# Around the seam to the expert slots: seven instead of ten table rows on ScalarE, one lower part moved from GpSimd to VectorE, small operations ahead of the subtractions, constant products on TensorE

### Which function is being tuned?

```python
scores = maximum(layernorm(x) @ gate_W + gate_b, EPS)       # 2048 nodes, 512 features, 8 experts
p = softmax(scores); topk_mask = one_hot(top_k(p, 2)).sum(-2) > 0
w = maximum(p, 0.1); w = w / (sum of the chosen two)
comb = where(topk_mask, w, 0)
y = einsum('bsd,edf->bsef', x_norm, expert_W) + expert_b
out = einsum('bsef,bse->bsf', y, comb) / 2;  x = x + out
```

### What does the change do?

Constants and the engine that makes the fifth lower part: `LO_EARLY` is 4, and `early_lo(4)` goes from GpSimd to VectorE, which then cuts experts 4 to 7. `ACT_ROWS` goes from ten rows to seven. `targets()` and `cut_lo(4)` stand ahead of slot 0, and `cut_lo(5)`, `cut_lo(6)` and `cut_lo(7)` inside slots 0, 1 and 2; the weights' steps move one slot later. TensorE gets products on constants, whose results nobody reads: 6 of 512 columns ahead of the last tile's transposes, then 12, 22 and 6 of 256 columns.

```diff
--- before.py
+++ after.py
@@ -66,6 +66,7 @@
 EDGE = 64.0
 RH = 8
 EARLY = 5
+LO_EARLY = 4
 DVE_EARLY = (0, 1, 2)
 
 
@@ -818,8 +819,6 @@
                             deviation(c, slice(0, TC))
                     deviation(NC - 1, slice(0, 2))
                     deviation(NC - 1, slice(2, TC))
-                    pool.wait_ge(xn2_s, NC * TC - 2)
-                    early_lo(4)
 
                 @block.scalar
                 def _(act):
@@ -1236,6 +1235,10 @@
                     def turn_norm(c):
                         if c + 1 < NC:
                             pe.wait_ge(e_lo, (c + 2) * KF)
+                        else:
+                            pe.wait_ge(x2_s, c * TC + 1)
+                            for _ in range(6):
+                                pe.matmul(p_m[:, 0, :], pick[:, 0, :], b4_rows[:], start=True, stop=True)
                         for i in range(TC):
                             if c < NC - 1:
                                 pe.wait_ge(xn2_s, c * TC + i + 1)
@@ -1392,7 +1395,7 @@
             AT_SEL, AT_PR, AT_REST, AT_Q, AT_SLOT, AT_TO, AT_STORES = 1, 3, 20, 21, 25, 31, 51
 
 
-            ACT_ROWS = tuple(range(2, 32, 3))
+            ACT_ROWS = tuple(range(2, 30, 4))
             DVE_ROWS = tuple(i for i in range(2 * NT) if i not in ACT_ROWS)
             ROW_ORDER = tuple(range(2 * NT))
 
@@ -1492,7 +1495,10 @@
                         dve.wait_ge(sc_step, steps[0])
 
                     def cut_lo(e):
-                        dve.wait_ge(ewhi_s, e - EARLY + 1)
+                        if e < EARLY:
+                            dve.wait_ge(ewhi_a_s, EARLY)
+                        else:
+                            dve.wait_ge(ewhi_s, e - EARLY + 1)
                         dve.tensor_tensor(ew_lo[:, e], ew_raw[:, e], ew_hi[:, e].bitcast(F32), ALU.subtract).then_inc(ewlo_s, 1)
 
                     dve.sem_inc(y_s, XR)
@@ -1543,10 +1549,8 @@
                     begun = col[:].rearrange("p a t -> p (a t)")[:, 0:NS]
                     step(dve.tensor_reduce(begun, cmp_s, AX.X, ALU.add))
                     step(dve.tensor_scalar(slot_e[:], begun, -1.0, None, ALU.add))
-                    step(dve.tensor_scalar(need[:], begun, -float(EARLY), 1.0, ALU.add, ALU.max))
+                    step(dve.tensor_scalar(need[:], begun, -float(LO_EARLY), 1.0, ALU.add, ALU.max))
                     assert steps[0] == AT_SLOT
-                    cut_lo(EARLY)
-                    cut_lo(EARLY + 1)
 
                     def targets():
 
@@ -1610,19 +1614,21 @@
 
                     def beside(s):
 
+                        if s < E - LO_EARLY - 1:
+                            cut_lo(LO_EARLY + 1 + s)
                         if s == 0:
-                            cut_lo(EARLY + 2)
-                            targets()
                             dve.wait_ge(eb_in, 16 * E)
-                        elif s == 1:
+                        elif s == 2:
                             shares()
-                        elif s == 2:
+                        elif s == 3:
                             normal()
-                        elif s == 3:
+                        elif s == 4:
                             by_pick()
-                        elif s == 4:
+                        elif s == 5:
                             stored()
 
+                    targets()
+                    cut_lo(LO_EARLY)
                     lo(0, 0)
                     slot_tiles(dve, body, first=2)
                     for t in range(NT):
@@ -1644,6 +1650,13 @@
                         mm = pe.matmul(counts[:, t + 1:, :], prefix_sb[:, 1, :], sel_bf[:, t:t + 1, :].broadcast_to([P, NT - t, E]),
                                        start=False, stop=(t == NT - 1), skip_group_check=True)
                     mm.then_inc(prefix_done, 1)
+
+                    def idle_products(count):
+
+                        for _ in range(count):
+                            pe.matmul(p_y[:, XR - 1, 0:2 * P], prefix_sb[:, 0, :], prefix_sb[:].rearrange("p a c -> p (a c)"), start=True, stop=True)
+
+                    idle_products(12)
                     pe.wait_ge(sc_step, AT_Q)
                     later = [i for i in ROW_ORDER if i >= NT]
                     for n, i in enumerate(ROW_ORDER):
@@ -1655,6 +1668,7 @@
                             pe.matmul(node_later, one_r[:, i, :], own_q[:, i, :], start=(i == later[0]), stop=(i == later[-1]), skip_group_check=True)
                         mm = pe.matmul(node_any, one_r[:, i, :], own_q[:, i, :], start=(n == 0), stop=(n == 2 * NT - 1), skip_group_check=True)
                     mm.then_inc(node_done, 1)
+                    idle_products(22)
 
                     def turn(k, r):
                         pe.wait_ge(xg_in[r], k * 16 + 16)
@@ -1665,12 +1679,14 @@
                     def body(s, k, r, last):
                         if not last:
                             turn(k + (r + 1) // XR, (r + 1) % XR)
+                        if isinstance(s, int) and s == 0:
+                            idle_products(6)
                         e = pe.value_load(slot_e[0:1, bass.ds(s, 1)], min_val=0, max_val=E - 1)
-                        if isinstance(s, int) and s < XR:
-                            pe.wait_ge(ewlo_s, pe.value_load(need[0:1, s:s + 1], min_val=1, max_val=E - EARLY))
+                        if isinstance(s, int) and s <= XR:
+                            pe.wait_ge(ewlo_s, pe.value_load(need[0:1, s:s + 1], min_val=1, max_val=E - LO_EARLY))
                             pe.sem_inc(carried, 1)
-                        elif isinstance(s, int) and s == XR:
-                            pe.wait_ge(ewlo_s, E - EARLY)
+                        elif isinstance(s, int) and s == XR + 1:
+                            pe.wait_ge(ewlo_s, E - LO_EARLY)
                         pe.wait_ge(xtlo_s, s + 1)
                         pe.wait_ge(y_s, s + 1)
                         for f in range(KF):
@@ -1683,7 +1699,7 @@
 
                     turn(0, 0)
                     pe.wait_ge(sc_step, AT_SLOT)
-                    pe.wait_ge(ewlo_a_s, EARLY)
+                    pe.wait_ge(ewlo_a_s, LO_EARLY)
                     slot_tiles(pe, body, first=2)
     return nc
```

### What does the profiler show before the change?

How to read it: one execution, slowest core, us unless ns; L and a number is a source line. 1 busy time by engine, 2 the same in 40 slices (tenths; PEclk the granted TensorE clock), 3 DMA queues, 4 the chain that set the end, 5 groups by cost and what they waited for, 6 DMA issues and landing times. The chain is left out here.

```text
span 751.5 us, 14890 instructions
## 1 busy us (share of the span) xinstructions
PE 677.4 (90%) x5734; PEld 597.0 (79%) x5735; DVE 594.0 (79%) x956; ACT 461.4 (61%) x776; POOL 215.3 (29%) x204
## 2 busy tenths in 40 slices
PE   8797889999999999999999999799983599999940
PEld 6585749999999999999999999577752488888830
DVE  6969898888889999999989998778879663334466
ACT  4636589888889889888988983655566211111100
POOL 2220001212213322232321332123341356666520
PEclk9999999999999999999999999899996599999985
DMA  9500003111011111011020004961013145444499
GB/s 316 202 1 0 1 6 98 55 58 54 32 58 41 45 58 58 29 58 58 3 66 3 2 1 169 346 224 57 24 67 135 43 154 171 165 167 165 156 373 367
DMA packets 37022, 76.77 MB, mean 102 GB/s; under 512 B 4129, under 2 KB 5409, under 8 KB 36961
## 3 DMA queue, kind: packets, MB, share of 16 engines
q1 hardware_dynamic: 30720, 55.47, 20.9%
q0 software_dynamic: 6240, 20.45, 8.2%
HBM read 57.30 MB, written 18.61 MB: 101 GB/s over the span
## 5 line engine op out<-in xcount | busy, mean ns | idle before, releaser
L893 ACT ACTIVATE sg<-p_s,d_bias 128x512 fp8e4<-128x512 f32 x504 | 294.4, 742 | 41.1 <-PE p_s L1168 41.1
L1301 PE MATMUL p_acc<-uv,m 128*128 128x195 bf16 x2048 | 257.4, 248 | 0.2 <-DVE m L955 0.2
L1295 PE MATMUL p_acc<-uv,sg 128*128 128x195 bf16 x2048 | 257.3, 248 | 0.2 <-DVE sg L950 0.2
L1295 PEld LDWEIGHTS p_acc<-uv,sg 128*128 128x128 fp8e4 x2048 | 180.5, 98 | 4.5 <-DVE sg L950 0.6
L1301 PEld LDWEIGHTS p_acc<-uv,m 128*128 128x128 fp8e4 x2048 | 180.2, 97 | 0.6 <-DVE m L955 0.4
L786 POOL TENSOR_TENSOR sums<-sums,scale 128x520 f32<-128x520 f32 x32 | 45.0, 1408 | 321.4 <-DVE sums L966 321.4
L950 DVE SCALAR_TENSOR_TENSOR sg<-sg,adj 128x512 uint32<-128x512 uint32 x128 | 113.6, 888 | 2.3 <-ACT sg L893 1.3
L955 DVE TENSOR_TENSOR m<-sg,adj 128x512 uint32<-128x512 uint32 x128 | 103.2, 807 | 4.4
L1480 ACT ACTIVATE xt_hi<-p_t 128x512 fp32r<-128x512 f32 x39 | 23.3, 598 | 108.9 <-PE p_t L1662 108.9
L966 DVE TENSOR_REDUCE sums<-p_acc 128x130 f32<-128x390 f32 x128 | 69.2, 561 | 25.1 <-PE p_acc L1301 19.4
L1575 DVE TENSOR_TENSOR ring<-p_y,eb_bc 128x512 f32<-128x512 f32 x39 | 27.0, 691 | 70.9 <-issue 42.2
(11 more groups left out here) (268 smaller groups left out, 956.7 us busy)
## 6 DMA issues: line engine op xcount, KB each, us to landing
adj_in<-in_adj_t SPq DMA_DIRECT2D x28, 512.0 KB, 3.7
ew_raw<-in_expert_w SPq DMA_DIRECT2D x8, 1024.0 KB, 14.3
x<-in_x SPq DMA_DIRECT2D x4, 1024.0 KB, 8.4
xn_d<-num SPq DMA_DIRECT2D x4, 1024.0 KB, 4.4
back<-yn_d SPq DMA_DIRECT2D x4, 1024.0 KB, 11.5
back<-yn_d SPq DMA_DIRECT2D x8, 512.0 KB, 9.3
out_x<-x SPq DMA_DIRECT2D x16, 256.0 KB, 5.1
xs<-in_x SPq DMA_DIRECT2D x3, 1024.0 KB, 10.4
```

Source lines behind the costliest of these rows:

```text
L893: act.activation(sg[:, half % RH, g % GH, j, :], p_s[:, n % 2, :], ACT.Sign, bias=d_bias[:, t, h:h + 1], saturate=False).then_inc(sign_don ...
L1295: pe.matmul(p_acc[:, i, DXX // 2:DXX], sg[:, ring, g, j, here], uv[:, first + j, h, 1].rearrange("p k d -> p (k d)"), start=(first + j == ...
L1301: mm = pe.matmul(p_acc[:, i, 0:DXX // 2], m1[:, ring, g, j, here], uv[:, first + j, h, 0].rearrange("p k d -> p (k d)"), start=False, stop ...
```

### What were the times without the change?

| | us |
|---|---|
| median of 3 runs | 755.05 (754.02 to 757.59) |
| the profiled execution's own time | 753.34 |
| its span in the trace | 751.5 |
| TensorE busy | 677.4 (90%) |
| VectorE busy | 594.0 (79%) |
| ScalarE busy | 461.4 (61%) |
| GpSimd busy | 215.3 (29%) |

### What happened to the run time?

The edit hardly moved the run time (-0.46%).

| | before | changed |
|---|---|---|
| median of 11 runs, us | 755.23 (754.02 to 757.59) | 752.02 (749.40 to 756.00) |
| ratio, 95% interval | | 0.9954 (0.9937 to 0.9972) |
| profiled execution, own time, us | 753.34 | 756.00 |
| its span in the trace, us | 751.5 | 754.2 |
| TensorE busy, us | 677.4 | 687.7 |

A forecast was written before the change was run, and what follows sets the result against it. VectorE was taken to set the pace at the seam, TensorE from slot 7 on. Wait 1.2, row table 1.4 and slots 1.0 sum to 3.6 us less, 751.4 us; range 749.0 to 754.8.

The forecast's parts named there:

- The wait for GpSimd: End of the choice of experts: moving the lower part to VectorE frees about 1.5 us, of which some 1.2 should count.
- The rows: Row table: with seven rows on ScalarE and 25 on VectorE, it comes 1.4 us sooner.
- The first slot: Start of slot 0: with small target operations beside the gathers, it begins some 1.7 us sooner against the row table.
- The clock: Slot 0: constant products lift the clock from 0.50; twelve products fall from 0.43 to 0.23 us, some 2.3 us less.
- Most of it eaten by subtractions in the slots: Slots 0 to 2: three 2.28 us subtractions make VectorE need about 4.5, 4.5 and 6 us; only 1.0 us remains gained.
- The sum: Whole kernel: 1.2 + 1.4 + 1.0 = 3.6 us less, 751.4 us.
- the way to be slower: Slots 0 and 1 stay at low clock (about 4.6 us), transfers stretch 1 us in three slots: 4 us more, 759 us.

### Why was the prediction right, and which step of it failed?

The main cause of the measured gain, 752.02 us against 755.23: the path over the seam, from the end of the last layer to the bias of the eighth expert slot, got 4.2 us shorter in the traces (72.67 to 68.43 us), 1.7 by an operation that no longer waits for GpSimd, 1.5 by a table that ScalarE no longer ends, and 1.0 in the slots, where two larger effects cancel.

What each part of the change is worth in the end is another split, read by adding them one after the other. The seven rows and the new order (targets ahead of the subtractions) alone took 1.55 and 1.07 us off the path, to 70.05 us, and the kernel took 752.46 us: that is most of the gain. The products on constants, added to them, took off 1.45 us more (750.86 us). The lower part moved to VectorE, added last, gave the 1.67 us of the wait and took 1.48 us back in the slots, net 0.2 us (752.02 us). Each path is from one trace, and the medians are too close together to rank these last three kernels.

**The wait for GpSimd, forecast at 1.2 us.** A small VectorE operation on scores took 1.64 us and ended with a 4.60 us GpSimd subtraction. With the subtraction moved to VectorE it took 0.17 us, and the stretch over the end of the choice went from 19.60 to 17.91 us. Over all kernels it was 17.89 to 17.92 us in the four without the GpSimd subtraction and 19.58 to 19.60 in the four with it. The mechanism was right and the size short, by 0.5 us: I had the second batch of scores arrive too late to let all of it count. They came 0.84 us sooner than before (14.09 us behind the last layer's addition instead of 14.93), since the clock was 1.00 instead of 0.50 over the last transposes, and VectorE went from the first choice to the second without a wait. The Trainium skill ("SBUF — State Buffer", section "SBUF: two separate sides") describes a port pair that GpSimd shares with VectorE operations in a two-port mode or with two SBUF inputs: an exclusive lock, held for a whole instruction, so that the other fully blocks. The trace agrees with the block: with the subtraction put back on GpSimd the operation ended at 568.62 us and the subtraction at 568.59. In which mode the small operation ran no run shows.

**The rows, forecast at 1.4 us.** From the seam to the table it was 14.22 us before and 12.68 after; with the ten rows put back alone it was 14.22 again, and the kernel took 753.76 us. Right.

**The first slot, forecast 1.7 us sooner against the table.** This step failed: it began 8.94 us behind the table before and 8.20 after, 0.74 sooner. The second gather was indeed issued in 0.96 us instead of 2.02, but the first kept its 1.3 us and the second's data landed only 0.8 us sooner. Between landing and slot the turn got 0.5 us shorter at the higher clock, but six products on constants were put in, 0.66 us.

**The clock, forecast to be at its upper level in slot 0.** The granted clock there was 0.50, the 1.2 GHz level, and is 1.00, the 2.4 GHz level; a product takes 0.23 us instead of 0.43. With all products on constants left out it was 0.50 again, the first bias came 2.4 us later, and the kernel took 754.07 us instead of 752.02. Luck has a part here: the clock was 1.00 over all of slot 0 in three of the five traces with the products, in none of the three without. The six products ahead of the last transposes, for which the forecast had no term, are the likely reason for the higher clock there: 1.00 in all five traces with them, 0.50 in two of three without.

**Most of it eaten by subtractions in the slots.** Forecast was 1.0 us sooner at the lower part of the seventh slot, where TensorE took over the chain of waits before; measured were 1.2 there and 1.0 at the eighth bias. TensorE took over one slot later than forecast, 33.9 us behind the table. The sum came out near partly by luck, from terms that were each off: the first bias came 3.25 us sooner (15.58 to 12.33 us behind the table), with 0.7 instead of 1.7 from the start of the slot, and from the first bias to the second, with a subtraction between, VectorE took 3.4 us and not 4.5, since it had no idle time ahead of the second bias where I had counted about 1 us of register reads; to the third bias, with the last subtraction and five share operations between, it took 6.3 us where 6 was forecast. Moving the fifth lower part back to GpSimd made the stretch from table to eighth bias 1.5 us shorter and the one over the choice 1.7 us longer.

**What was missed is that the parts depend on each other.** Put into the kernel before by themselves, the products gave nothing: 755.56 us, ratio 1.0006 (0.9991 to 1.0020). The first bias came 2.0 us sooner, but the gather of slot 3 still waited for the target operations, TensorE idled 0.89 and 1.23 us, and slot 2 ran at 0.50 instead of slot 0. The new order alone, with the rows, gave 752.46 us; with it the products took another 1.4 us off the stretch from table to eighth bias. Moving only the target operations back cost 2.0 us there, but by the second gather, which was issued beside a subtraction again and left TensorE idle for 1.71 us, and by the clock, at 0.50 as slot 0 began; the gather of slot 3 cost nothing in that trace.

**The sum, 3.6 us, and the way to be slower.** From the last layer to the end the trace has 3.59 us less, the medians 3.2. That 3.59 is so near to the forecast is luck: the path to the eighth bias gained 0.6 us more than forecast, and 0.65 us were lost again behind it, 0.25 until the last bias and 0.4 after it, which no experiment looked into. The feared case, a clock that stays low, was tried by leaving the products out: 754.07 us and not 759, since the other gains remain. The stretched transfers came (gathers of 2.19 and 2.05 us, a scatter of 3.12), but neither TensorE nor VectorE is seen to wait for them.

### What carries over to other kernels?

Read a seam in stretches between fixed operations: each of these gains was 1 to 2 us, while the same code ahead of the seam moved by 6 us from one trace to another. Products on constants paid here only where the next transfer was ready when they had done their work: without an earlier gather TensorE idled two slots later and the clock fell there. Where the clock falls differs from trace to trace, so one trace does not give their worth. And where a subtraction on GpSimd blocks a small VectorE operation for 1.7 us, moving it to VectorE is hardly a gain (0.2 us here) as long as VectorE sets the pace of what follows: count both ends.

### What did the runs show of the hardware?

- The clock after a gap is not told by the gap alone. In the changed kernel TensorE idled 2.30 us ahead of slot 4 and the clock stayed at 1.00; without the products it idled 2.32 us at the same place, and after the first three products the clock was 0.50 until about 617 us. One thing that differed is what ran before: the first was at 1.00 since about 592 us, the second only since about 600. Whether that is the reason no run shows. With the products in the kernel before, it fell after two short gaps of 0.89 and 1.23 us too.
- Beside a 2.28 us subtraction of two SBUF operands on VectorE an indirect scatter that started 0.03 us behind it took 3.12 us instead of 1.0, and ended 0.87 us after it: nearly all of its own time came after the other's end. The Trainium skill ("SBUF — State Buffer", section "SBUF: two separate sides") describes this, for VectorE operations in a two-port mode, as descriptors that GpSimd cannot write while VectorE holds the port. The trace agrees for the subtraction beside which the scatter started, but not for one that follows at once: in the kernel before, a gather issued at 588.92 us ended at 590.94, inside a second subtraction (590.02 to 592.30) that took its usual 2.28 us.
- Six products of 512 columns put into a stretch of about 1.7 us in which TensorE idled ahead of its last transposes went with a clock of 1.00 there in all five traces that had them. Of the three without them two had 0.50, and eight transposes took 1.97 us instead of 1.11.
